# Correlation on two row halves, sums on POOL, exponentials masked by DVE, and a new order of stages, in an autocorrelation layer with a low-rank FFN

### What does this kernel compute?

```python
def _autocorrelation(Q, K, V):                     # heads only split the columns
    qf, kf = jnp.fft.fft(q, axis=2), jnp.fft.fft(k, axis=2)
    corr = jnp.fft.ifft(qf * jnp.conj(kf), axis=2).real
    topk = int(C * np.log(L))                      # 9
    w, idx = jax.lax.top_k(corr.transpose(0, 1, 3, 2), topk)
    w = jax.nn.softmax(w, axis=-1)
    pos = jnp.arange(L)[:, None]
    for i in range(topk):
        g = jnp.minimum(idx[:, :, None, :, i] + pos, L - 1)
        out = out + w[:, :, None, :, i] * jnp.take_along_axis(v, g, axis=2)

def _ffn(x, A, B, Wr, br):
    scores = H * softmax(einsum('bsd,hd->bsh', x, Wr) + br)
    low = einsum('bsd,hrd->bshr', x, A)
    return SCALING * einsum('bshr,hor,bsh->bso', low, B, scores)

x = x + _autocorrelation(layernorm(x), ctx, ctx)
x = x + _ffn(layernorm(x), A, B, Wr, br)
```

### What does the change do?

- The query is normalised by ACT (`normalised`), so `FD`, `bias` and `bq` go. Its statistics, and those of the second LayerNorm, come from ACT passes with a summed output (`mean`, `deviation`, `deviation2`) in place of `bn_stats` on DVE.
- The spectrum of `x` is laid out as two halves of 256 columns on partitions 0 to 63 and 64 to 127. DVE multiplies it with `KQ` into four products `P` of 256 columns, POOL adds and subtracts them (`QK`), and the correlation is matmuls over 64 rows each, the two halves in two PSUM banks.
- ACT takes one exponential, in place in PSUM; DVE multiplies it with a mask (`left2` equal to NEG). `dtop`, `nmax` and `shift` move from POOL to DVE.
- The FFN's result is half a sequence per slot, through `pO` instead of `pWr` and `pWi`, and scaled behind the matmul. The order of stages on every engine is new, the loop runs over 41 slots instead of 38, and `pT` shares the bank `pU`.

```diff
-        SLOTS = range(-1, NG + 5)
+        SLOTS = range(-2, NG + 7)
 # tensor
+            def spectrum(s):
+                wait(pe, a_q, s + 1)
+                wait(pe, v_P, 2 * s)
...
+                for p in range(2):
+                    for h in range(2):
+                        last = mm(pQ[64 * h:64 * h + 64, halves[p]], M["FQ"][:, 64 * p:64 * p + 64],
+                                  q[s % 2][:, halves[h]], start=True, stop=True)
+            def correlation(s):
+                wait(pe, g_QK, 2 * (s + 1))
+                wait(pe, v_W, 2 * s)
+                for t in range(2):
+                    for p, k in enumerate(("CR", "CI")):
+                        for h in range(2):
+                            rows = slice(64 * h, 64 * h + 64)
+                            last = mm(corr[2 * h + t], QK[p][rows, tiles[t]], M[k][rows, :],
+                                      start=(p == 0), stop=(p == 1))
 # order of a slot on PE: transposed_z(s-5), transposed_W(s-2), inverse(s-3), spectrum(s), spectrum_of_W(s-2),
 #   context UR(s+1), transposed_x(s-3), context UI(s+1), low(odd s-3), ffn_half(s-6), correlation(s), low(even s-3)
-                        mm(pC[:, t, :], QK[:, 0, tiles[t]], M["C1"], start=True, stop=False)
-                        last = mm(pC[:, t, :], QK[:, 1, tiles[t]], M["C2"], start=False, stop=True)
-                mm(pB, FD[n // 2 % 2][:, :], mv1[n // 2 % 2][:, 0:1], start=True, stop=True).then_inc(t_b, 1)
-                mm(pQ[:, :], FD[s // 2 % 2][:, :], X[:, columns(s)], start=True, stop=True).then_inc(t_Q, 1)
 # scalar
+            def mean(j):
+                act.activation(squares[:, :], X[:, j * D:(j + 1) * D], ACT.Copy, scale=1.0 / D,
+                               accum_out=mean1[j % 2][:, :]).then_inc(a_mean1, 1)
+            def deviation(j):
+                act.activation(squares[:, :], X[:, j * D:(j + 1) * D], ACT.Square, bias=mean1[j % 2][:, :], scale=-1.0,
+                               accum_out=ss1[:, :]).then_inc(a_ss1, 1)
+            def deviation2(j):
+                act.activation(squares[:, :], x2[j % 3][:, :], ACT.Square, bias=nm2[:, :],
+                               accum_out=ss2[:, :]).then_inc(a_ss2, 1)
+            def normalised(n):
+                act.activation(q[n % 2][:, :], X[:, columns(n)], ACT.Identity, bias=nb1[n // 2 % 2][:, :],
+                               scale=rs1[n // 2 % 2][:, :]).then_inc(a_q, 1)
...
+                    wait(act, v_shift, c + 1)
                     for k in range(NT):
-                        last = act.activation(E[c % 2][:, k, :], pC[:, k, :], ACT.Exp, bias=shift[c % 2][:, k:k + 1])
-                    last.then_inc(a_E, 1)
-                    wait(act, v_left2, NT * (c + 1))
-                    for k in range(NT):
-                        last = act.activation(left2[c % 2][:, k, :], left2[c % 2][:, k, :], ACT.Exp,
-                                              bias=shift[c % 2][:, k:k + 1])
+                        last = act.activation(corr[k], corr[k], ACT.Exp, bias=shift[c % 2][:, k:k + 1])
 # order on ACT: zThi, WThi, WT, deviation, etop, normalised(s+1), lnsum, le, UR(s+1), xT(s-3), the four exponentials,
 #   UI(s+1), ffn(s-6), Chi(s+3), deviation2, mean
 # gpsimd
-                        pool.tensor_tensor(E[c % 2][:, at, :], E[c % 2][:, at, :], left2[c % 2][:, at, :],
-                                           ALU.subtract).then_inc(g_W, 1)
+                    for p, op in enumerate((ALU.add, ALU.subtract)):
+                        wait(pool, v_P, 2 * s + p + 1)
+                        wait(pool, t_C, s)
+                        pool.tensor_tensor(QK[p][:, :], P[:, 2 * p, :], P[:, 2 * p + 1, :], op).then_inc(g_QK, 1)
 # order on POOL: RI[1] of s-3, WTlo, ve2 and rs2, Clo(s+2), X of s-7, ve1, rs1 and nb1, nm2, the two QK(s), RI[0] of s-2, rs2l
 # vector
-                    dve.bn_stats(st2[:, h % 2, :], mine).then_inc(v_st, 1)
-                        dve.scalar_tensor_tensor(QK[:, i, :], pQ[:, :], bq[s // 2 % 2][:, :], of[s % 2][:, :],
-                                                 ALU.subtract, ALU.mult).then_inc(v_QK, 1)
+            def with_K(p, s):
+                dve.tensor_tensor(P[:, 2 * p:2 * p + 2, :], pQ[:, :].rearrange("p (a c) -> p a c", a=2),
+                                  KQ[s % 2][:, 1 - p:3 - p, :], ALU.mult).then_inc(v_P, 1)
+                    dve.scalar_tensor_tensor(x2[j % 3][:, cols[h % 2]], pO[:, :], 1.0, X[:, columns(h)], ALU.mult, ALU.add,
+                                             accum_out=xs2[j % 2][:, h % 2:h % 2 + 1]).then_inc(v_x2, 1)
+                        wait(dve, a_E, 2 * c + b + 1)
+                        dve.scalar_tensor_tensor(W[c % 2][:, 2 * b:2 * b + 2, :], left2[:, 2 * b:2 * b + 2, :], NEG,
+                                                 pC[b][:, 0:2, :], ALU.is_equal, ALU.mult).then_inc(v_W, 1)
 # order on DVE: MAX8, zTlo, nmax, left1, ninth, dtop, left2, lraw, x2(s-3), nlmax, stop, with_K(0), shift, with_K(1),
 #   z, lrec, first PW product of s-2, the two W, the other three PW products, X of the last sequences
```

More of the change, by code:

```diff
@@ L15 @@
 NT = GW // 128
+HALF = GW // 2
 NG = NSEQ * D // GW
@@ L132, in build @@
         pQ = ps("pQ", [128, GW])
-        pC = ps("pC", [128, NT, L])
-        pT = ps("pT", [128, GW])
+        pC = [ps(f"pC{i}", [128, NT, L]) for i in range(2)]
         pWr = ps("pWr", [128, GW])
@@ L229, in _ @@
[L229 to L235, removed]
+                n, f = s + 1, s - 7
+                if there(s):
+                    r = s % RING
+                    wait(sp, d_k[r], 64 * (s // RING + 1))
+                    sp.dma_start(UR[r][0:1, :], ctx[s // 2][127:128, cols[s % 2]]).then_inc(d_last[r], 16)
@@ L236, in _ @@
+                m = s + 2
+                if m % 2 == 1 and there(m) and there(m + 4):
+                    wait(sp, c_Clo, m + 1)
+                    sp.dma_start(CTX[m // 2 % 2][:, :], ctx[m // 2 + 2]).then_inc(d_ctx[m // 2 % 2], 16)
+                if s == -1:
                     sp.wait_ge(d_x[0], 16)
                     sp.dma_start(X[:, 2 * D:3 * D], x[2]).then_inc(d_x[0], 16)
[L238 to L242, removed]
+                j = s // 2 + 3
@@ L243, in _ @@
+                if s % 2 == 0 and there(s) and j < NSEQ:
+                    wait(sp, d_x[j % 2], 16 * (j // 2))
+                    sp.dma_start(X[:, j * D:(j + 1) * D], x[j]).then_inc(d_x[j % 2], 16)
                 if f % 2 == 1 and there(f) and f // 2 < BY_POOL:
@@ L246, in _ @@
                     sp.dma_start(out[f // 2], X[:, (f - 1) * GW:(f + 1) * GW]).then_inc(d_out, 16)
[L247 to L252, removed]
+                f = s - 6
+                if there(f) and f // 2 >= BY_POOL:
+                    wait(sp, v_out, f + 1 - 2 * BY_POOL)
+                    sp.dma_start(out[f // 2, :, cols[f % 2]], X[:, columns(f)]).then_inc(d_out, 16)
             sp.wait_ge(d_out, 16 * (NSEQ + DIRECT))
@@ new lines, in transposed_W, with inverse @@
+            def transposed_W(g):
+                wait(pe, v_W, 2 * (g + 1))
+                wait(pe, a_UI, min(g + 3, NG))
+                for t in range(NT):
+                    last = nc.tensor.transpose(pU[:, tiles[t]], W[g % 2][:, t, :], M["I"])
+                last.then_inc(t_WT, 1)
+            def inverse(h):
+                wait(pe, a_XT, h)
+                f = h - 4
+                if there(f):
+                    wait(pe, a_F, f + 1) if f // 2 < BY_POOL else wait(pe, v_out, f + 1 - 2 * BY_POOL)
+                for p, k in enumerate(("DR", "DI")):
+                    wait(pe, g_RI, 2 * h + p + 1)
+                    last = mm(pO[:, :], M[k], RI[p][:, :], start=(p == 0), stop=(p == 1))
+                last.then_inc(t_O, 1)
@@ new lines, in transposed_x, with transposed_z @@
+            def transposed_x(h):
+                wait(pe, v_x2, h + 1)
+                for t in range(NT):
+                    at = h % 2 * GW + t * 128
+                    last = nc.tensor.transpose(pO[:, tiles[t]], x2[h // 2 % 3][:, at:at + 128], M["I"])
+                last.then_inc(t_XT, 1)
+            def transposed_z(e):
+                wait(pe, v_z, e // 2 + 1)
+                wait(pe, v_P, 2 * min(e + 5, NG))
+                nc.tensor.transpose(pZ, z[:, :, :].rearrange("p h r -> p (h r)"), M["I"]).then_inc(t_zT, 1)
@@ L309, in bias, with ffn_half @@
-            def bias(n):
-                wait(pe, a_FD, n // 2 + 1)
-                mm(pB, FD[n // 2 % 2][:, :], mv1[n // 2 % 2][:, 0:1], start=True, stop=True).then_inc(t_b, 1)
+            def ffn_half(f):
+                wait(pe, v_zTlo, f // 2 + 1)
+                wait(pe, a_XT, min(f + 4, NG))
+                if not there(f + 3):
+                    wait(pe, v_out, f - 2 * BY_POOL)
+                split_product(pO[:, :], [m[:, :] for m in zThl], [m[:, cols[f % 2]] for m in BThl]).then_inc(t_F, 1)
@@ new lines, in _ @@
+                if there(h):
+                    inverse(h)
+                if there(s):
```

(120 more changed lines are left out.)

417 lines of the change are left out of this document (193 added, 224 removed).

### What does the profiler show before the change?

One profiled execution on the slowest core, in us unless ns is written; L12 is line 12 of the kernel. 1 busy time (PEld: TensorE's weight loads), 2 busy tenths in 40 slices (PEclk: granted clock), 3 DMA queues, 4 the chain that ended last, 5 costly groups with the idle time before them and its releaser, 6 DMA issues.

```text
span 407.6 us, 6398 instructions
## 1 busy us (share of the span) xinstructions
PE 350.5 (86%) x1792; PEld 250.1 (61%) x1792; DVE 334.6 (82%) x1116; ACT 219.9 (54%) x626; POOL 286.6 (70%) x401
## 2 busy tenths in 40 slices
PE   5566899989899898989899898989899898988875
PEld 2364566666666676666666576666666576665543
DVE  3057899989797989979797989979797989979763
ACT  2316565665655566665655566665655566654401
POOL 1114788787787968777787968777787968776630
PEclk9869999999999999999999999999999999999999
DMA  6834534325253543525254543525353333212102
GB/s 222 221 81 111 141 87 111 84 75 155 79 156 104 148 112 68 147 72 155 80 155 105 148 112 69 142 76 155 81 155 103 105 103 86 71 26 79 52 0 103
DMA packets 20418, 44.16 MB, mean 108 GB/s; under 512 B 4120, under 2 KB 5144, under 8 KB 20384
## 3 DMA queue, kind: packets, MB, share of 16 engines
q1 hardware_dynamic: 20384, 43.76, 39.6%
HBM read 18.52 MB, written 8.39 MB: 66 GB/s over the span
## 4 chain that ended last, share of the span: by engine, by line
POOL 41%; PE 30%; DVE 11%; issue 7%; ACT 6%; DMA 3%; SPq 1%; POOLq 0%; DVEq 0%; ACTq 0%
POOL RI L545 10%; POOL X L524 8%; PE pO L380 7%; DVE QK L718 5%; POOL WTlo L552 5%; POOL E L588 5%; PE pC L354 4%; PE pC L355 3%; PE pL L299 3%; PE pQ L371 3%; POOL Clo L564 2%; DMA Ks<-UI 2%; POOL rs L582 2%; POOL rs L533 2%; ACT ffn L484 2%
## 5 line engine op out<-in xcount | busy, mean ns | idle before, releaser
L545 POOL TENSOR_TENSOR RI<-PW 128x512 f32<-128x512 f32 x64 | 80.2, 1273 | 10.7 <-DVE PW L652 10.7
L354 PE MATMUL pC<-M_sb,QK 128*128 128x128 f32 x256 | 53.6, 292 | 28.9 <-DVE QK L718 28.1
L588 POOL TENSOR_TENSOR E<-E,left 128x256 f32<-128x256 f32 x64 | 45.6, 733 | 29.4 <-ACT left L504 29.4
L380 PE MATMUL pO<-RI,M_sb 128*128 128x512 f32 x128 | 61.5, 598 | 4.0 <-POOL RI L545 3.9
L354 PEld LDWEIGHTS pC<-M_sb,QK 128*128 128x128 f32 x256 | 39.5, 195 | 34.4 <-DVE QK L718 33.4
L355 PE MATMUL pC<-M_sb,QK 128*128 128x128 f32 x256 | 50.2, 278 | 0.0
L500 ACT ACTIVATE E<-pC,shift 128x128 f32<-128x128 f32 x128 | 36.6, 369 | 22.9 <-POOL shift L570 22.9
L552 POOL TENSOR_TENSOR WTlo<-WT,WThi 128x512 fp32r<-128x512 f32 x32 | 40.6, 1270 | 5.3 <-ACT WT L472 4.1
L299 PEld LDWEIGHTS pL<-ABT,xT 128*128 128x128 f32 x256 | 34.2, 190 | 15.7 <-issue 14.3
L564 POOL TENSOR_TENSOR Clo<-CTX,Chi 128x512 fp32r<-128x512 f32 x31 | 40.1, 1294 | 3.6 <-ACT Chi L464 3.6
L504 ACT ACTIVATE left<-left,shift 128x128 f32<-128x128 f32 x128 | 41.1, 412 | 0.0
(11 more groups left out here) (126 smaller groups left out, 869.1 us busy)
## 6 DMA issues: line engine op xcount, KB each, us to landing
X<-in_x SPq DMA_DIRECT2D x16, 512.0 KB, 4.4
CTX<-in_ctx SPq DMA_DIRECT2D x15, 512.0 KB, 3.6
out<-X SPq DMA_DIRECT2D x13, 512.0 KB, 5.0
K<-UR SPq DMA_DIRECT2D x32, 128.0 KB, 2.2
Ks<-UR SPq DMA_DIRECT2D x32, 128.0 KB, 2.3
K<-UI SPq DMA_DIRECT2D x32, 128.0 KB, 2.2
Ks<-UI SPq DMA_DIRECT2D x32, 128.0 KB, 2.4
out<-X SPq DMA_DIRECT2D x6, 256.0 KB, 2.0
```

The source lines that it names most:

```text
L354: mm(pC[:, t, :], QK[:, 0, tiles[t]], M["C1"], start=True, stop=False)
L380: last = mm(pO[:, :], M[k], RI[p][:, :], start=(p == 0), stop=(p == 1))
L545: pool.tensor_tensor(RI[p][:, :], PW[:, of, :], PW[:, of + 1, :], op).then_inc(g_RI, 1)
L588: pool.tensor_tensor(E[c % 2][:, at, :], E[c % 2][:, at, :], left2[c % 2][:, at, :], ALU.subtract).then_inc(g_W, 1)
```

### What were the times without the change?

| | |
|---|---|
| median of 3 runs | 413.38 us (411.88 to 413.7) |
| the profiled execution's own time | 410.17 us |
| its span in the trace | 407.6 us |
| busy, share of the span | PE 350.5 (86%), DVE 334.6 (82%), POOL 286.6 (70%), ACT 219.9 (54%) |
| chain that ended last, by engine | POOL 41%, PE 30%, DVE 11%, issue 7%, ACT 6%, DMA 3% |
| mean granted TensorE clock | 0.987 of full speed |

### What happened to the run time?

The kernel now needs 3.9% less time.

The changed kernel takes 395.94 us (median of 4 runs, 395.52 to 398.14) against 412.63 us for the kernel before, measured beside it: ratio 0.9611, 95% interval 0.9566 to 0.9656. Its profiled execution took 398.14 us, the span in the trace is 396.3 us.

What follows compares the result with a forecast made beforehand. The prediction took the order of dependencies through in-order queues, no engine alone, to bound the repeated slots. It summed 413.4 - 31 (shorter slots) + 8 (longer drain) = 390 us, range 377 to 410.

Steps and rivals of the forecast that it cites:

- What bounds the kernel: In the repeated slots, the order of dependencies, through POOL's queue to QK and PE, bounds, no engine alone; 11.48 us per slot.
- The sizes: Per slot: DVE 10.1 to about 9.95 us, masks 0.4 each, three small operations 0.55 together, ACT about 7.5, POOL 9.1.
- PE's matmuls stay alike: TensorE's matmul work per slot is unchanged by the change; PE works about 10.4 us in a slot.
- 10.5 us per slot, with VectorE near its limit: Repeated slots fall from 11.48 to 10.5 us, with DVE near its limit and half a microsecond of waits.
- 31 us saved over 32 slots: Gain in the repeated slots: 32 times 0.98 us, or 31 us less.
- 8 us given back by one more slot to drain: At the end of the loop, one more, partly empty slot to drain gives back about 8 us.
- The other side: ACT's exponentials behind copies awaiting PE make DVE's masks wait 2.2 us per slot: 12.2 us, some 444 us; slower: 0.17.

### Why the time came out as forecast, and which steps of the account did not hold

The change made the kernel faster by 16.7 us (412.63 to 395.94; forecast 390, range 377 to 410). Two causes stand out.

First, its new order takes away a wait that held every second slot. In the kernel before, ScalarE's two copies of the FFN's result stood in its list ahead of the exponential of the top 9. They waited 3.13 us for TensorE's last FFN matmuls, while the sum, the logarithm, the shift and with them GpSimd's list and the next group's products waited behind. With nothing but these two copies moved behind the logarithm, the kernel before took 394.04 us (ratio 0.954, interval 0.951 to 0.957). That run shows that this wait held the old order. It brought 0.60 us per slot, of the 0.77 us that the whole change brought; it is as fast in all because its start is not longer. That the changed kernel too lives on the absence of this wait is read from its trace and not shown by a run: ScalarE's FFN copy stands still there for at most 0.7 us, and not for TensorE, and of the 4.1 us in 100 that ScalarE is idle ahead of the exponential of the top 9, 3.5 are for its own input from VectorE. The copy was not put back ahead of it in the new order.

Second, in the new order TensorE's time counts, and the change shortens it: the two row halves of the correlation overlap. With the same matmuls ordered one half after the other, the changed kernel took 412.78 us, no faster than the kernel before.

- *What bounds the kernel.* The prediction said that no engine alone does, but a round of dependencies. That held: with the statistics left out, 1.38 us of VectorE's work per slot, the kernel before stayed at 410.98 us (interval of the ratio 0.9945 to 1.0005), and with half of the correlation left out it fell by 5 us only. But it put the round into GpSimd's queue, and did not ask what the first instruction of that chain, ScalarE's copy, was doing ahead of the softmax. With `dtop`, `nmax` and `shift` (the small operations of the softmax) taken out of GpSimd's list the kernel before gained 2 us, against 18 for the copies.
- *The sizes.* VectorE was put at 9.95 us per slot and came to 9.6; the masks were estimated at 0.4 us and take 0.42; the three small operations at 0.55 and take 0.19 + 0.16 + 0.15 = 0.50. ScalarE was put at 7.5 us and came to 7.9. GpSimd was put at 9.1 us, as before, though these three operations (0.25 + 0.23 + 0.21 us there) leave it; it came to 8.7.
- *"PE's matmuls stay alike."* This step failed. TensorE's work fell from 10.4 to 10.0 us per slot. The correlation took 2.05 us in the chain of the kernel before. Its two row halves now run at the same time: 1.16 us, and 1.68 when the same 16 matmuls are ordered one half after the other. The Trainium skill, "TensorEngine Tiling (Array Packing)", section "Key Properties", says that different tiles of the array can execute weight loads and matmuls in parallel; the trace agrees, at 1.68 / 1.16 = 1.45 times. So the new order alone is not the gain: it makes TensorE's time count (0.41 us of slot for 0.52 us of work), which in the old order hardly counted (0.10 for some 0.9), and the overlap then keeps that time short.
- *10.5 us per slot, with VectorE near its limit.* The slot was 10.52 us in the middle of the run, 10.45 over all groups. In part this is luck. VectorE waits 0.9 us per slot, by its busy share, where half a microsecond was forecast, and works 0.35 us less than forecast; the two cancel. The engine nearest to its limit is TensorE, at 10.0 of 10.52 us.
- *31 us saved over 32 slots.* The term was mis-sized: 23.7 us over 31 slots. The 11.48 us of the kernel before were taken from the middle of its run; its first slots, with no FFN behind them yet, took 8 to 11 us, and its mean is 11.22.
- *8 us given back by one more slot to drain.* The drain gave back 1.9 us. What gave back 10.5 us was the start, which the prediction did not look at, though one of the three slots that the loop gained lies there. ScalarE now rounds the context two slots earlier, and stood still 10.28 us there for a load that is issued behind its first copy. With those loads issued at the start the first correlation's search came 8.7 us earlier and the kernel took 389.91 us. The two errors, some 8 us too much saved and 4 us too little given back, make 12 us between the two profiled executions. The medians lie 5 us further apart than these, for a reason that the traces do not show, so the forecast was too low by 6 us only; that too is luck.
- *The other side.* The feared wait of VectorE's masks for the exponentials is there, 4.2 us in 100, 0.44 us per slot, and not 2.2.

What the other parts brought beside the order is known in part. In the changed kernel, `dtop`, `nmax` and `shift` put back on GpSimd cost 8.8 us, and two `bn_stats` (LayerNorm's statistics) more on VectorE, 1.37 us per slot, 25.4 us. So VectorE's time, worth nothing in the old order, is worth something in the new one. These costs and that of the correlation's order add up to more than the gain, so they are no shares of it. The part that the single FFN half per slot has in it was not tried alone.

### What carries over to other kernels?

In a list that an engine runs in order, look first for an instruction that waits long with cheap work behind it that others need: here, moving two copies behind one small exponential and a logarithm brought as much as rewriting the kernel. Before giving an engine less work, ask whether its work counts at all in the order as it stands: 1.38 us per slot less on VectorE brought nothing in the old order, and 1.37 us per slot more cost 25.4 us in the new one. A stage that is moved earlier needs its loads earlier as well, and its first pass has to be looked at apart from the repeated one.

### What did the runs show of the hardware?

A tiny VectorE operation with all its operands in SBUF can take as long as GpSimd's operation that runs at the time. In the kernel before with the softmax's tail moved to VectorE, GpSimd's and VectorE's timelines show it:

```profile
176.96 2.50 POOL L539 TENSOR_TENSOR RI<-PW 128x512 f32<-128x512 f32 x2 [4.32 <-DVE PW L629]
179.41 1.27 POOL L546 TENSOR_TENSOR WTlo<-WT,WThi 128x512 fp32r<-128x512 f32 x1
```

```profile
178.51 0.97 DVE L645 TENSOR_SCALAR nmax<-top 128x4 f32<-128x4 f32 x1
179.40 0.08 DVE L647 MATCH_VALUE_LOAD left<-top,pC 128x8 f32 x1
```

`nmax`, 4 elements per partition, ends at 179.48 us, with GpSimd's `RI` at 179.46, and takes 1.04 us in the mean. In the changed kernel, with its result in PSUM, it takes 0.16 us, also while GpSimd's `RI` runs:

```profile
152.80 1.28 POOL L589 TENSOR_TENSOR RI<-PW 128x512 f32<-128x512 f32 x1
```

```profile
153.88 0.16 DVE L707 TENSOR_SCALAR pC<-top 128x4 f32<-128x4 f32 x1
```

The Trainium skill, "SBUF — State Buffer", section "Who interferes with whom", says that a VectorE `tensor_scalar` in a two-port mode shares ports with GpSimd, that whichever of the two is issued first keeps them for the whole instruction, and that the other fully blocks. The trace agrees in that `nmax` ends with `RI`; it does not show the mode. The same section says that a VectorE instruction with two inputs in SBUF contends with a GpSimd instruction that reads SBUF. The changed kernel keeps the exponentials in PSUM, and its mask products take 0.42 us, where they took 0.61 with both inputs in SBUF; whether sharing makes all of that difference was not tried.
